# Interaction tower with two softmax layers: embeddings turned by VectorE in 32x32 blocks, value rows by transposes, opening reordered

### Which function is being tuned?

```python
e = stack([tbl_f[ids[:, f]] for f in range(40)], axis=1)      # (512, 40, 32)
res = e
for wq, wk, wv, cw in layers:                                  # two layers of 200 outputs
    phi = einsum('bfk,bgk->bkfg', e * wk, res * wq)
    alpha = softmax(phi, axis=2)                               # over the 40 fields f
    x = alpha * transpose(e * wv, (0, 2, 1))[:, :, :, None]
    res = einsum('bkc,cj->bjk', x.reshape(B, 32, -1), cw[0])
    outs.append(res)
z = concatenate(outs, axis=1).sum(axis=-1)
h = concatenate([z, dense_ctx], axis=1)
y = relu(relu(h @ W_top1 + b_top1) @ W_top2 + b_top2) @ W_top3
```

### What does the change do?

- `emb` is laid out [partition, field, tile] instead of [partition, tile, field], and VectorE writes it straight from `rows` with `transpose` (32x32 blocks), in four parts of 13, 13, 10 and 4 fields. Each part has a semaphore of its own on its gathers. For block 0 this is done before VectorE's first step, for later blocks at the ends of steps 19 to 22. TensorE's 160 products and ScalarE's copy go, with TensorE's waits for them.
- The readers of `emb` (`ways` on GpSimd, the shuffle into `wd` on VectorE) now read it through a rearranged view.
- `vt` is made by `transpose` in place of a product with the identity.
- ScalarE's split of `rows` goes from step 20 to the ends of steps 24 and 25, and ScalarE runs one Exp on a single column at its start.
- In the opening, the scaling, maximum and shift of `wd` of octet 0 come one step later, and in step -1 GpSimd does `spread_diag(0)`, then the weighing of tile 2, then the arguments of tile 3 (before: tile 3, tile 2, `spread_diag(0)`).

```diff
-EMB_STEP = 20
+EMB_STEP, SPLIT_STEP = 19, 24
+EMB_PARTS = 4
+PART_ENDS = (0, 13, 26, 36, F)
...
+def octet_wd(n, ahead):
+    o = octet_at(n, ahead - 1)
+    if o == 0:
+        return o
+    o = octet_at(n, ahead)
+    return None if o == 0 else o
...
-        emb = sb("emb", [P, BLOCK_TILES, F])
+        emb = sb("emb", [P, F, BLOCK_TILES])
...
 # GpSimd
-                    ).then_inc(rows_in, 16)
+                    ).then_inc(rows_in[part_of(f)], 16)
...
+                if n == -1:
+                    spread_diag(0)
+                    weigh0(n + 3)
+                    below0_times_r(n + 4)
+                else:
+                    below0_times_r(n + 4)
+                    weigh0(n + 3)
...
-                o = octet_at(n, 5)
+                o = octet_wd(n, 5)
...
-                o = octet_at(n, 3)
+                o = octet_wd(n, 3)
...
-                                       emb[:, at_o:at_o + OCT, :].unsqueeze(1).to_broadcast([P, 3, OCT, F]),
+                                       emb[:, :, at_o:at_o + OCT].rearrange("p f t -> p t f").unsqueeze(1).to_broadcast([P, 3, OCT, F]),
...
-                if tile(n + 1):
+                if tile(n + 1) and n >= 0:
                     spread_diag(n + 1)
 # VectorE
+            def turn_emb(t, q):
+                dve.wait_ge(rows_in[q], rows_by(t, q))
+                need(dve, ways_ready, BLOCK_OCTS * t)
+                need(dve, wd_spread, 2 * BLOCK_OCTS * t)
+                these = slice(PART_ENDS[q], PART_ENDS[q + 1])
+                dve.transpose(emb[:, these, :], rows[:, these, :]).then_inc(emb_ready, 1)
...
-                        dve.stream_shuffle(wd[o % 2][:, :, h, :], emb[:, at_o:at_o + OCT, :],
+                        dve.stream_shuffle(wd[o % 2][:, :, h, :], emb[:, :, at_o:at_o + OCT].rearrange("p f t -> p t f"),
...
-                o = octet_at(n, 4)
+                o = octet_wd(n, 4)
...
+                q = n % BLOCK_TILES - EMB_STEP
+                if tile(n) and 0 <= q < EMB_PARTS and n // BLOCK_TILES + 1 < BLOCKS:
+                    turn_emb(n // BLOCK_TILES + 1, q)
+
+            for q in range(EMB_PARTS):
+                turn_emb(0, q)
 # ScalarE
+            act.activation(warm[:, :], sign, ACT.Exp)
-            def keep_emb(t):
-                act.wait_ge(emb_turned, t + 1)
...
-                if n > 0 and n % BLOCK_TILES == EMB_STEP and n // BLOCK_TILES + 1 < BLOCKS:
-                    keep_emb(n // BLOCK_TILES + 1)
-                    split_rows(n // BLOCK_TILES + 1)
...
+                if here and SPLIT_STEP <= n % BLOCK_TILES < SPLIT_STEP + 2 and n // BLOCK_TILES + 1 < BLOCKS:
+                    split_rows(n // BLOCK_TILES + 1, n % BLOCK_TILES - SPLIT_STEP)
 # TensorE
-            def turn_emb(t):
-                pe.wait_ge(rows_in, 16 * F * (t + 1))
-                for f in range(F):
-                    for g in range(GROUPS):
-                        at_g = slice(g * K, (g + 1) * K)
-                        last = pe.matmul(wide_emb[at_g, f * BLOCK_TILES:(f + 1) * BLOCK_TILES], rows[:, f, :],
-                                         ident[:, at_g], start=True, stop=True)
-                last.then_inc(emb_turned, 1)
...
-                        last = pe.matmul(wide_vt[:, at_i], rows_i[:, i, h, :], ident, start=True, stop=True)
+                        last = pe.transpose(wide_vt[:, at_i], rows_i[:, i, h, :], ident)
...
-                if n > 0 and n % BLOCK_TILES == EMB_STEP and n // BLOCK_TILES + 1 < BLOCKS:
-                    pe.wait_ge(exp1_ready, NI * n)
-                    turn_emb(n // BLOCK_TILES + 1)
-                    pe.wait_ge(emb_ready, n // BLOCK_TILES + 2)
...
-            turn_emb(0)
-            pe.wait_ge(emb_ready, 1)
```

More of the change, by code:

```diff
@@ L27, with part_of @@
 GATHER_STEPS = 18
-EMB_STEP = 20
+EMB_STEP, SPLIT_STEP = 19, 24
+EMB_PARTS = 4
+PART_ENDS = (0, 13, 26, 36, F)
+def part_of(f):
+    return sum(f >= end for end in PART_ENDS[1:])
 A, R, V = range(3)
@@ L131, in build @@
         w3 = sb("w3", [P, H2 // P])
+        warm = sb("warm", [P, 1])
         spare = e1[0][:, :, :, :].rearrange("p b i g -> p (b i g)")
@@ L144, in build @@
                        piece_of(rows_i[:, :, :, :].rearrange("p i h q -> p (i h q)"), 0),
-                       piece_of(emb[:, :, :].rearrange("p t f -> p (t f)"), 0)]
+                       piece_of(emb[:, :, :].rearrange("p f t -> p (f t)"), 0)]
         first_layer_homes = [piece_of(x0_pad[i][:, :], j) for i in range(2) for j in range(2)]
@@ L155, in build @@
         wide_x0t = wide_flat[:, 0:TCHUNKS * P]
-        wide_emb = wide_flat[:, 0:F * BLOCK_TILES]
         wide_vt = wide_flat[:, 0:2 * NI * P]
@@ L179, in build @@
         mask_w_ready = sem("mask_w_ready")
-        rows_in = sem("rows_in")
-        emb_turned = sem("emb_turned")
+        rows_in = [sem(f"rows_in{q}") for q in range(EMB_PARTS)]
         emb_ready = sem("emb_ready")
@@ L233, in build, with rows_by @@
         stored = sem("stored")
+        def rows_by(t, q):
+            return 16 * (PART_ENDS[q + 1] - PART_ENDS[q]) * (t + 1)
         def need(eng, semaphore, count):
@@ L286, in _ @@
                     sp.wait_ge(rows_split, 2 * BLOCKS)
-                    sp.wait_ge(emb_turned, BLOCKS)
+                    sp.wait_ge(emb_ready, EMB_PARTS * BLOCKS)
                     sp.wait_ge(vt_turned, BLOCKS)
@@ L354, in spread_v, with below0_times_r @@
                                    ALU.mult).then_inc(vsel_ready, 1)
[L356 to L362, removed]
+            def below0_times_r(m):
+                if tile(m):
                     w = ways[m // OCT % 2]
@@ L372, in step, with weigh0 @@
                                        ALU.mult).then_inc(args0_ready, 1)
-                if tile(n + 3):
-                    m = n + 3
+            def weigh0(m):
+                if tile(m):
                     pool.wait_ge(norm0_ready, m + 1)
@@ L378, in step @@
                                        ALU.mult).then_inc(weighed0, 1)
+            def step(n):
+                if tile(n - 1):
+                    if n == 1:
+                        pool.wait_ge(mask_w_ready, 1)
+                    spread_v(n - 1)
+                if n == -1:
[5 more added lines that the diff above has]
+                    weigh0(n + 3)
                 if tile(n + 2):
@@ L400, in step @@
                     at_o = OCT * (o % BLOCK_OCTS)
-                    pool.wait_ge(emb_ready, o // BLOCK_OCTS + 1)
+                    pool.wait_ge(emb_ready, EMB_PARTS * (o // BLOCK_OCTS + 1))
                     pool.tensor_tensor(ways[o % 2][:, :, :, :],
-                                       emb[:, at_o:at_o + OCT, :].unsqueeze(1).to_broadcast([P, 3, OCT, F]),
+                                       emb[:, :, at_o:at_o + OCT].rearrange("p f t -> p t f").unsqueeze(1).to_broadcast([P, 3, OCT, F]),
                                        field_w[:, :, :].unsqueeze(2).to_broadcast([P, 3, OCT, F]),
@@ L409, in step @@
                         pool.wait_ge(rows_split, 2 * (t + 1))
-                        pool.wait_ge(emb_turned, t + 1)
+                        pool.wait_ge(emb_ready, EMB_PARTS * (t + 1))
                     gather(t + 1, (r - 1) * F // GATHER_STEPS, r * F // GATHER_STEPS)
-                if tile(n + 1):
+                if tile(n + 1) and n >= 0:
                     spread_diag(n + 1)
@@ L457, in prepare @@
                     at_o = OCT * (o % BLOCK_OCTS)
-                    dve.wait_ge(emb_ready, o // BLOCK_OCTS + 1)
+                    dve.wait_ge(emb_ready, EMB_PARTS * (o // BLOCK_OCTS + 1))
                     need(dve, diag_ready, OCT * (o - 1))
                     for h in range(2):
-                        dve.stream_shuffle(wd[o % 2][:, :, h, :], emb[:, at_o:at_o + OCT, :],
+                        dve.stream_shuffle(wd[o % 2][:, :, h, :], emb[:, :, at_o:at_o + OCT].rearrange("p f t -> p t f"),
                                            [KH * h + k % KH for k in range(K)]).then_inc(wd_spread, 1)
-                o = octet_at(n, 4)
+                o = octet_wd(n, 4)
                 if o is not None:
@@ L499, in _, with split_rows @@
             act.wait_ge(loads_in, LOADS)
-            def keep_emb(t):
-                act.wait_ge(emb_turned, t + 1)
[L503 to L512, removed]
+            act.activation(warm[:, :], sign, ACT.Exp)
+            def split_rows(t, h):
+                if h == 0:
+                    for q in range(EMB_PARTS):
+                        act.wait_ge(rows_in[q], rows_by(t, q))
+                    need(act, vt_turned, t)
+                act.copy(rows_i[:, :, h, :].rearrange("p i (k f) -> p i k f", f=FB),
+                         rows[:, :, KH * h:KH * (h + 1)].rearrange("p (i f) k -> p i k f", f=FB)).then_inc(rows_split, 1)
             def keep_vt(t):
@@ L631, in keep_z @@
                     act.copy(zt[0:HG, 2:4, lo:lo + OCT_ROWS], zt_ps[:, 2:4, :]).then_inc(z_kept, 1)
-            keep_emb(0)
-            split_rows(0)
+            split_rows(0, 0)
```

(1 more changed line is left out.)

### Where does the old version spend its time?

One profiled execution on the slowest core, in us unless ns is written; L12 is line 12 of the kernel. 1 busy time (PEld: TensorE's weight loads), 2 busy tenths in 40 slices (PEclk: granted clock), 3 DMA queues, 4 the chain that ended last, 5 costly groups with the idle time before them and its releaser, 6 DMA issues.

```text
span 2750.1 us, 89749 instructions
## 1 busy us (share of the span) xinstructions
PE 2602.5 (95%) x40636; PEld 1988.3 (72%) x40636; DVE 1997.4 (73%) x1698; ACT 1834.5 (67%) x2144; POOL 1905.0 (69%) x984
## 2 busy tenths in 40 slices
PE   1599999999999999999999999999999999999978
PEld 1477777777777777777777777777777777777755
DVE  0387877777778787778778787867777778787752
ACT  0377777676767777677666777767776777777752
POOL 6878878666668777676767878767676666767620
PEclk9799999999999999999999999999999999999998
DMA  1021233223223333322323333223232323323242
GB/s 36 2 70 48 70 85 93 82 85 96 85 85 91 94 90 88 91 81 82 96 84 87 90 87 97 83 81 94 81 97 81 91 81 96 91 82 110 86 136 88
DMA packets 136298, 231.94 MB, mean 84 GB/s; under 512 B 16636, under 2 KB 103484, under 8 KB 135917
## 3 DMA queue, kind: packets, MB, share of 16 engines
q1 hardware_dynamic: 130796, 223.56, 27.6%
q0 software_dynamic: 5120, 2.63, 0.7%
HBM read 213.02 MB, written 13.11 MB: 82 GB/s over the span
## 4 chain that ended last, share of the span: by engine, by line
PE 74%; DVE 7%; DMA 7%; ACT 6%; issue 3%; POOL 3%; ACTq 0%; POOLq 0%
PE wide L697 18%; PE bank_r L681 17%; PE bank_r L708 13%; PE bank_q L721 11%; PE wide L672 6%; DVE e L427 4%; ACT e L523 4%; DMA inv_bc<-inverse 3%; PE bank_z L758 3%; DMA inverse<-inv 3%; PE bank_q L729 2%; PE bank_q L738 2%; DVE inv L473 2%; POOL rows L325 1%; ACT bank_i L530 1%
## 5 line engine op out<-in xcount | busy, mean ns | idle before, releaser
L427 DVE TENSOR_TENSOR e<-e,bank_i 128x2000 f32<-128x2000 f32 x512 | 1145.5, 2237 | 530.6 <-ACT bank_i L530 530.6
L523 ACT ACTIVATE e<-wide 128x1600 f32<-128x1600 f32 x640 | 964.1, 1506 | 304.1 <-PE wide L697 300.9
L697 PE MATMUL wide<-xr,diag 32*128 32x200 f32 x10240 | 616.7, 355 | 34.3 <-ACT e L523 18.3
L681 PE MATMUL bank_r<-cw,x0t 128*128 128x200 f32 x3328 | 634.5, 342 | 3.3 <-ACT x0t L552 3.3
L681 PEld LDWEIGHTS bank_r<-cw,x0t 128*128 128x128 f32 x3328 | 556.0, 191 | 64.2 <-issue 60.3
L697 PEld LDWEIGHTS wide<-xr,diag 32*128 32x128 f32 x10240 | 421.9, 185 | 220.9 <-issue 111.8
L708 PE MATMUL bank_r<-e,consts 128*32 128x200 f32 x10240 | 511.2, 336 | 5.0 <-ACT res L574 4.1
L530 ACT COPY bank_i<-inv_bc 128x400 f32<-128x400 f32 x512 | 254.6, 497 | 320.7 <-DMA inv_bc<-inverse 176.7
L339 POOL TENSOR_TENSOR diag<-wd,consts 128x1280 f32<-128x1280 f32 x128 | 307.0, 2399 | 230.5 <-PE wide L697 230.2
L376 POOL TENSOR_TENSOR x_pad<-x_pad,ways 128x1600 f32<-128x1600 f32 x128 | 462.1, 3610 | 1.5 <-DVE x_pad L481 1.5
L721 PE MATMUL bank_q<-e,vsel 128*32 128x200 f32 x8192 | 449.8, 337 | 2.3 <-ACT stage L584 2.3
(11 more groups left out here) (78 smaller groups left out, 1793.6 us busy)
## 6 DMA issues: line engine op xcount, KB each, us to landing
inv_bc<-inverse SPq DMA_DIRECT2D x512, 200.0 KB, 3.2
cw<-in_cw SPq DMA_DIRECT2D x303, 312.5 KB
inverse<-inv SPq DMA_DIRECT2D x128, 100.0 KB
rows<-in_tbl,ids_sb POOLq DMA_INDIRECT x160
e<-in_cw SPq DMA_DIRECT2D x6, 312.5 KB
x_pad<-in_cw SPq DMA_DIRECT2D x4, 312.5 KB
cw<-in_cw SPq DMA_DIRECT2D x1, 1200.0 KB
cw<-in_w SPq DMA_DIRECT2D x1, 800.0 KB
```

The source lines that it names most:

```text
L427: dve.tensor_tensor(part, part, inv_ps.unsqueeze(1).to_broadcast([P, NI, 2 * G1]), ALU.mult).then_inc(norm1_ready, 1)
L523: act.activation(e1[n % 2][:, :, i, :], wide[:, :, 0:2 * G1], ACT.Exp).then_inc(exp1_ready, 1)
L681: last = pe.matmul(res_ps, x0t[:, c, :], cw0[:, c, :], start=c == 0, stop=c == TCHUNKS - 1)
L697: last = pe.matmul(wide[:, b, h * G1:(h + 1) * G1], diag[at_b, h, i, :, :].rearrange("p k f -> p (k f)"), xr[n % 2][at_b, h, :], start=Tru ...
```

### How fast was the old version?

| | before |
|---|---|
| median of 3 runs | 2751.04 us (2747.81 to 2753.95) |
| profiled execution: its own time, its span | 2751.9 us, 2750.1 us |
| mean granted TensorE clock | 0.986 of full speed |
| busy: PE, DVE, ACT, POOL | 95%, 73%, 67%, 69% |
| the chain that ended last: PE, DVE, DMA, ACT, issue, POOL | 74%, 7%, 7%, 6%, 3%, 3% |

### Faster or slower?

The edit saved 1.3% of the run time.

| | before | after |
|---|---|---|
| median time | 2751.89 us (2747.81 to 2753.95, 4 runs) | 2716.23 us (2713.8 to 2718.9, 4 runs) |
| ratio to before, 95% interval | | 0.9874 [0.9862, 0.9887] |
| profiled span | 2750.1 us | 2714.0 us |
| mean granted TensorE clock | 0.986 | 0.992 |
| busy: PE, DVE, ACT, POOL | 95%, 73%, 67%, 69% | 95%, 74%, 67%, 70% |

A forecast was written before the change was run, and what follows sets the result against it. The prediction took TensorE to bound the kernel from its first layer-1 product on, GpSimd the opening. Step 20 (25.5), value rows (3.7) and opening (14) sum to 43 us, less 2 us: 2710 us, range 2697 to 2726.

The forecast's parts named there:

- the standstill of TensorE in step 20: Step 20, three blocks: removing products and copy (7.1 us) and slow x0 transposes (1.4 us) saves 8.5 us each, 25.5 us.
- The value rows: Value rows: 20 passes in 2.44 us become 10, saving 1.2 us three times, 3.7 us in all.
- The opening: Kernel start, GpSimd as the path: `ways` starts 8.7 us earlier, reordered passes give 5 us more, about 14 us.
- Its first half: Opening: VectorE's last small part takes 0.4 us, so `ways` starts at about 55 instead of 63.7, 8.7 us earlier.
- the new order of GpSimd's passes: Opening: tile 3's two 2.88 us passes follow tile 2's weighing; tile 2's transposes and copy end last, 5 us more.
- The allowance against the gain: Busy steps: VectorE's twelve transposes and ScalarE's splits, mostly in their idle quarter, take 2 us off the gain.
- the way to a slower kernel: Strided `emb` reads double `ways` passes and shuffles; with 1.8 us transposes, TensorE loses 74 us against 43: 2782 us; slower 0.02.

### Why was the prediction right in direction and a little high in size?

**The main cause is the standstill of TensorE in step 20, and that part was right.** The prediction charged the 160 products, the copy behind them and the slow transposes after it with 8.5 us, three times, 25.5 us; it read that cost from the trace and did not ask what held the products up. Between the two traces the three places gave 27.6 us. With the products, the copy and the wait put back into the changed kernel in these three steps alone it took 2745.0 us, 31 us more than the changed kernel and within 0.3% of before. With the products alone, nothing waiting for them, it still took 2742.8 us. So the wait for the copy is not the main price, as a second standstill comes where it is left out. The price is TensorE's own 160 small products, with the standstills in their midst, and the lower clock after them. Before the change the products of block 0 held TensorE from 506.71 to 512.53 us, 5.8 us for 3.3 us of work, because it stood for 2.4 us in their midst:

```profile
511.32 1.07 PE L657 MATMUL wide<-consts,rows 128*32 128x32 f32 x102 [2.44 <-issue]
```

With the products alone it stood twice and they took 7.8 us. The term was 2 us small because its one row stood for block 0, while the gains in blocks 1 and 2 were 9.8 and 9.5 us against 8.3 in block 0. The difference is in the clock. The kernel before, around the three places (busy us of PE, PEld, DVE, ACT, POOL, then granted clock, DMA share, GB/s):

```profile
505.00:520.00 15.00, 11.04 (x436) 9.14 (x425) 7.68 (x10) 8.34 (x9) 2.65 (x3) 0.89 0.28 80
1150.00:1165.00 15.00, 11.06 (x425) 9.26 (x429) 9.10 (x10) 8.19 (x8) 2.40 (x1) 0.78 0.31 89
1800.00:1815.00 15.00, 11.48 (x433) 9.22 (x429) 8.31 (x10) 8.54 (x8) 2.32 (x2) 0.77 0.27 83
```

The lower level of the clock lasted 3.4 us in block 0 and 6.8 us in blocks 1 and 2. In the trace of the kernel with the products alone the clock stayed up behind one of the three places, and that one cost 7.0 us instead of 9.2.

**The value rows were right.** Halving the passes was put at 3.7 us; it gave 1.2 us three times, 3.6 us. This is read from the two traces; the value rows were not put back by themselves.

**The opening was wrong: 14 us were forecast, 6.3 us came.** Its first half held. The last of VectorE's four parts took 0.31 us (0.4 estimated) and ended at 54.6, and `ways` starts 9.0 us earlier (8.7 forecast). The step that failed is the new order of GpSimd's passes, which was to bring 5 us more. The prediction moved tile 3's two passes behind tile 2's weighing and asked what would end last for the first layer-1 product; it named tile 2's transposes and copy, as if the copy could start when they were done. It did not follow the moved work to ScalarE. There the exponential of tile 3 stands, in program order, ahead of the copy of tile 2's x0, and that exponential now waits for the late passes until 103.8 us. The trade gains nothing: with GpSimd's old order put back the first layer-1 product starts at 106.93 us, exactly as in the changed kernel. With the exponential moved behind the copy it starts at 102.93 us. The Trainium skill's page "TensorE: Matmul & The Clock Gate" (section "Architectural detail: the array is 16× 32×32, not 1× 128×128") says that ScalarE's and VectorE's queues are strictly first in, first out; the trace agrees, with the copy at 105.26 though its transposes had ended at 102.1.

Of the 7.6 us by which the first product came earlier another 1.3 are gone by tile 3. In the profile of after the granted clock was 0.72 from 127 to 133 us, behind a wait of TensorE for a copy. The first twelve matmuls of tile 3's layer-0 output fell into it and took 3.98 us instead of 2.30. In another execution of the same opening (the kernel with the products put back in the three later steps) the clock there was 1.00; its reciprocal of tile 1 came 2.2 us earlier and that of tile 3 2.4 us. So some 2 us of the opening change from one execution to the next.

**The allowance against the gain was small: 2 us, where 4.9 were lost.** It named VectorE's transposes and ScalarE's splits. What was missed in the sum, though the prediction named it as the way to a slower kernel, is the stride: the shuffles take 0.73 us instead of 0.52 and the `ways` passes 2.78 instead of 2.26. The `ways` passes are not on the path in the loop. The two shuffles of each octet are, since VectorE does them ahead of the reciprocal, whose result (`inv`) then makes a trip through memory by DMA that the next work waits for: 21.8 us per such step instead of 21.3. With the old layout put back these steps are at 21.3 us again. The kernel as a whole then took 2710.9 us, 1 us less than the changed one, which is not clear of noise: the transposes now pay for the stride (up to 1.0 us instead of 0.61). From tile 3 to tile 126 its profile gained 4.8 us on that of the changed kernel, but those of two kernels that differ from it in the opening alone gained 2.2 and 2.4 us too. So how much of the 4.9 us is the layout stays open. The Trainium skill's page "SBUF — State Buffer" (section "Door 1: The DMA port swizzle") says that an access pattern which leaves a 16-byte line at each step pays for it, so that fp32 has four elements of free stride. The trace agrees: the pattern here steps by 32 elements, and the shuffle takes 1.4 times as long.

**The last stretch is not explained by the change.** From tile 126's reciprocal (VectorE's, of its softmax sums) to the end took 82.7 us before, 79.2 after, and between 76.9 and 86.5 in the profiles of five kernels that differ from the changed one elsewhere and not in that stretch. The 3.5 us in favour of the changed kernel's profile are thus not to be counted. That the total came out close is in part luck: the opening and the allowance lacked 10.6 us, and the last stretch and the stalls that were longer than their row gave 5.6 of them back.

**Why TensorE stood in the midst of the products was not tested.** The traces point to the loading of its instructions. With the products alone, exactly 256 instructions ran between the two standstills of each place, and each standstill ended 1.5 to 1.6 us after a 16 KB packet of the instruction queue was done.

### What carries over to other kernels?

Many tiny products on the engine that bounds the kernel cost more than their busy time: read the span from the first to the last on the chain, with the gaps and the slower work behind them, and give such a rearrangement to an engine with idle time. Where such a gap has no releaser, compare its end with the packets of the instruction queue. When work of one engine is moved later, follow its result to the consumer and look at what stands behind that consumer in its own queue. A new layout is paid by its readers: where a reader stands ahead of the instruction that starts a long dependent trip, 0.4 us of stride made the step longer by as much (in nine of 14 such steps here; in five the next step gave it back).

### What did the runs show of the hardware that was not expected?

- In a run of 160 fp32 products of 32 columns TensorE stood with no wait that the profile shows: once in each of the three places before (2.2 to 2.5 us), and twice at each place where nothing depended on them (1.6 to 2.4 us; in block 2 the second fell into the transposes behind them). In the latter kernel 256 instructions lay between the two each time, and the 16 KB packets of the instruction queue, which were done 1.5 to 1.6 us ahead of each restart, are the likely releaser.
- VectorE's transposes of 32x32 fp32 blocks took 0.61 us for 128x416 written without a stride, and at most 1.0 us written with a stride of 40 elements; so either side of the rearrangement has to pay for it.
- With the products alone, TensorE's granted clock fell behind such standstills in two of three places of the same kernel (mean 0.77 over 15 us) and stayed at full speed in the third.
